# Biases in one bf16 pass, expert products summed in PSUM, and the causal select on GpSimd, in a two-layer gated attention kernel

**Profile.** How to read it: one execution, slowest core, us unless ns; L and a number is a source line. 1 busy time by engine, 2 the same in 40 slices (tenths; PEclk the granted TensorE clock), 3 DMA queues, 4 the chain that set the end, 5 groups by cost and what they waited for, 6 DMA issues and landing times.

```text
span 2502.1 us, 33769 instructions
## 1 busy us (share of the span) xinstructions
PE 2274.8 (91%) x12106; PEld 879.4 (35%) x12106; DVE 1823.8 (73%) x3556; ACT 1186.7 (47%) x1298; POOL 149.6 (6%) x121
## 2 busy tenths in 40 slices
PE   5678999998989999999988889849999999999898
PEld 3443333333332333333333344322333333332455
DVE  6479888887778888888877442658988988984222
ACT  2314555553435666666634412012666666668111
POOL 3330000000210000000000001020000000000000
PEclk8879999999999999999989855866999999999899
DMA  6855040502123004040102102035004004000100
GB/s 223 211 186 69 2 69 2 69 2 43 39 43 64 2 6 65 2 69 1 51 8 54 35 17 67 28 101 79 2 2 65 5 4 66 2 2 1 38 17 17
DMA packets 96644, 114.32 MB, mean 46 GB/s; under 512 B 11803, under 2 KB 80290, under 8 KB 96106
## 3 DMA queue, kind: packets, MB, share of 16 engines
q1 hardware_dynamic: 95722, 110.38, 20.9%
q0 software_dynamic: 768, 1.84, 0.3%
HBM read 69.39 MB, written 43.06 MB: 45 GB/s over the span
## 4 chain that ended last, share of the span: by engine, by line
PE 77%; DVE 16%; issue 3%; DMA 1%; ACT 1%; SPq 1%; POOL 1%; POOLq 0%; DVEq 0%; ACTq 0%
PE ps L1265 21%; PE ps L1245 18%; PE ps L1298 16%; DVE mxb L1686 7%; PE ps L1180 4%; PE ps L1412 3%; PE ps L1181 3%; PE ps L1421 2%; PE ps L1187 2%; PE ps L1363 1%; PE ps L1170 1%; PE ps L1275 1%; PE ps L1128 1%; PE ps L1136 1%; DMA scr_v<-arena 1%
## 5 line engine op out<-in xcount | busy, mean ns | idle before, releaser
L1686 DVE TENSOR_REDUCE mxb<-ps 128x1 f32<-128x512 f32 (+4 forms) x2304 | 1352.6, 646 | 137.6 <-PE ps L1245 116.8
L973 ACT ACTIVATE arena<-ps 128x1024 f32<-128x1024 f32 (+4 forms) x1152 | 1078.0, 986 | 781.7 <-PE ps L1298 646.0
L1245 PE MATMUL ps<-arena 96*128 96x512 bf16 (+2 forms) x2688 | 783.3, 347 | 82.1 <-DVE mxb L1686 57.9
L1298 PE MATMUL ps<-arena 99*128 99x512 bf16 (+3 forms) x2304 | 665.7, 374 | 6.3 <-DMA arena<-scr_m 5.7
L1265 PE MATMUL ps<-arena 128*32 128x512 f32 (+4 forms) x4608 | 600.3, 593 | 1.2 <-ACT arena L973 1.2
L1245 PEld LDWEIGHTS ps<-arena 96*128 96x128 bf16 x2688 | 216.5, 98 | 702.1 <-issue 592.2
L1298 PEld LDWEIGHTS ps<-arena 99*128 99x128 bf16 (+1 forms) x2304 | 217.3, 99 | 233.1 <-ACT arena L973 30.8
L1265 PEld LDWEIGHTS ps<-arena 128*32 128x32 f32 (+1 forms) x4608 | 91.0, 108 | 193.8 <-issue 171.2
L790 POOL TENSOR_TENSOR rs<-ve,mhalf 128x4 f32<-128x4 f32 x33 | 33.5, 1015 | 1364.1 <-DVE ve L1595 1223.4
L1412 PE MATMUL ps<-xT,arena 128*128 128x512 f32 x192 | 85.7, 607 | 1.2 <-ACT xT L914 1.2
L1714 DVE COPY accS<-ps 128x512 f32<-128x512 f32 x48 | 33.0, 688 | 39.2 <-PE ps L1265 37.9
(11 more groups left out here) (211 smaller groups left out, 1438.2 us busy)
## 6 DMA issues: line engine op xcount, KB each, us to landing
arena<-scr_k SPq DMA_DIRECT2D x72, 256.0 KB, 8.3
arena<-scr_q SPq DMA_DIRECT2D x60, 256.0 KB, 12.8
scr_v<-arena SPq DMA_DIRECT2D x12, 1024.0 KB, 5.4
arena<-scr_v SPq DMA_DIRECT2D x12, 1024.0 KB, 16.5
scr_k<-arena SPq DMA_DIRECT2D x36, 256.0 KB, 3.1
scr_q<-arena SPq DMA_DIRECT2D x36, 256.0 KB, 2.1
arena<-scr_q SPq DMA_DIRECT2D x48, 64.0 KB, 2.3
scr_m<-mparts SPq DMA_DIRECT2D x144, 4.0 KB, 1.4
```

The costliest lines, as they stand in the source:

```text
L973: act.activation(probs[2 * (s % 2) + pair][0:kn, :, c0:CH], ps[0:kn, 2 * pair:2 * pair + 2, c0:CH], ACT.Exp, scale=scales[plan.units[u][0] ...
L1245: mm = pe.matmul(ps[:, b, at:at + n], sq[0:QROWS, j, q0:q0 + P], sk[0:QROWS, j, kb * CH:kb * CH + n], start=True, stop=not masked)
L1298: mm = pe.matmul(ps[0:kn, j, c0:CH], sk[0:QROWS + 3, j, kt * P:kt * P + kn], sq[0:QROWS + 3, j, qc * CH + c0:qc * CH + CH], start=True, st ...
L1686: dve.tensor_reduce(dst, ps[:, b, 0:nj * n].rearrange("p (j n) -> p j n", j=nj), AX.X, ALU.max).then_inc(ring_free, 1)
```

**Starting point.**

- time, median of 3: 2498.55 us (2496.87 to 2505.02)
- profiled execution, its own time and its span: 2504.23 us, 2502.1 us
- busy: TensorE, VectorE, ScalarE, GpSimd: 2274.8 (91%), 1823.8 (73%), 1186.7 (47%), 149.6 us (6%)
- chain of waits: TensorE, VectorE: 77%, 16%
- stage between attention 2 and 3 (1380 to 1690 us): TensorE, VectorE busy, granted clock: 248.19 us, 141.12 us, 0.72
- 620 to 820 us, with the B1 pieces: TensorE, VectorE busy, granted clock: 180.98 us, 152.34 us, 0.97

**Task.**

```python
x = x + tanh(g_xattn[0]) * xattn(ln(x), ctx)       # L0: causal self-attention (1), cross attention (2), dense layer
x = x + tanh(g_ffn[0]) * moe(ln(x))                # L0: shared expert for all rows, 8 experts for 512 rows
x = x + tanh(g_xattn[1]) * cross(ln(x), ctx)       # L1: attention 3, with biases
x = x + tanh(g_ffn[1]) * ffn(ln(x))                # L1: dequantised gated feed-forward

def xattn(i, c):
    a = relu(mha(i, i, i, causal) @ Wo1 + bo1);  a = ln(i + a) * g1 + b1
    c = relu(mha(c, c, a) @ Wo2 + bo2);          c = ln(c + c) * g2 + b2
    return ln(c + relu(c @ Wf + bf)) * g3 + b3

def moe(x):
    sh = ln(silu(x @ sw1.T + sb1) * (x @ sw2.T + sb2)) * s_ln_g + s_ln_b
    shared = sh @ sw3.T + sb3
    xm = x[index]                                   # 512 rows
    top = argmax(sigmoid(xm @ eg_w.T + eg_b) + exp_bias)
    w = softmax([shared score, score of top])
    h1, h2 = xm @ ew1[e].T + eb1[e], xm @ ew2[e].T + eb2[e]
    z = ln(silu(h1) * h2) * sel_ln_g + sel_ln_b
    out = z @ ew3[top].T + eb3[top]
    return shared.at[index].set(shared[index] * w[0] + out * w[1])
```

**Change tried.** The six bias rows are split by GpSimd into three bf16 parts, one to a partition, and added with one bf16 product against three rows of ones. The masking products of causal steps are left out; GpSimd instead sets the masked probabilities to zero after the exponential. The list MOE gets another order. An expert's biases are gathered from memory by index in place of a product with the one-hot rows. For the second expert products each expert's hidden rows are masked by its one-hot row, which is spread over the partitions by a bf16 product, and the eight products are summed in PSUM, in two halves of two row tiles. The Q3 pieces have two sets of buffers, and ScalarE forms the high part of the queries. In the diff, "..." marks what is left out.

```diff
...
-MOE = (both("SH_t", 0) + both("B2_o", 3) + both("SH_up", 0) + both("B2_wo", 3) + both("SH_t", 1) + [("SH_norm", 0)]
-       + both("B2_norm1", 3) + [("SH_h", 0)] + both("B2_h", 3) + both("SH_up", 1) + both("B2_wf", 3)
-       + both("SH_dn", 0) + [("SH_norm", 1)] + both("B2_norm2", 3) + [("SH_h", 1)] + both("SH_t", 2)
-       + both("B2_norm3", 3) + both("SH_up", 2) + both("SH_dn", 1) + [("G_h",), ("SH_norm", 2), ("SH_h", 2)]
-       + both("SH_t", 3) + [("G_x",)] + both("XG_t") + [("GATE",)] + both("SH_up", 3) + both("SH_dn", 2) + [("OH_t",)]
-       + [("EB", r) for r in range(R)] + [("GATE2",)] + four("EU", 0) + [("SH_norm", 3)] + four("EU", 1)
-       + [("E_mul", 0), ("SH_h", 3)] + four("EU", 2) + [("E_mul", 1)] + both("SH_dn", 3) + [("G_s",)] + four("EU", 3)
-       + [("E_mul", 2), ("E_mul", 3), ("E_norm",), ("E_h",)] + four("ED", 0) + [("E_sw",)]
-       + [i for r in range(1, R) for i in four("ED", r) + [("E_out", r - 1)]] + [("E_out", R - 1)]
-       + [("Q3_stats", 0), ("Q3_norm", 0)] + both("Q3_x", 0)
-       + [i for c in range(1, NC) for i in [("Q3_stats", c)] + both("Q3_q", c - 1) + [("Q3_norm", c)] + both("Q3_x", c)]
-       + both("Q3_q", NC - 1))
-MOE_NO_ENTRY = ("B2_norm1", "B2_norm2", "B2_norm3", "SH_norm", "G_h", "G_x", "G_s", "GATE2", "E_mul", "E_norm", "E_sw",
-                "E_out", "Q3_stats", "Q3_norm")
+MOE = (both("B2_o", 3) + both("SH_t", 0) + both("B2_wo", 3) + both("SH_up", 0) + both("B2_norm1", 3) + both("B2_h", 3)
+       + both("SH_t", 1) + [("SH_norm", 0)] + both("B2_wf", 3) + [("SH_h", 0)] + both("B2_norm2", 3) + [("SH_up", 1, 0)]
+       + both("B2_norm3", 3) + [("SH_up", 1, 1)] + both("SH_dn", 0) + both("SH_t", 2) + [("SH_norm", 1), ("G_h",)]
+       + both("SH_up", 2) + both("SH_t", 3) + [("SH_norm", 2)] + both("SH_up", 3) + [("SH_h", 1)] + both("SH_dn", 1)
+       + both("XG_t") + [("GATE",), ("G_b",)] + four("EU", 0) + [("SH_h", 2)] + four("EU", 1) + [("OH_t",)]
+       + both("SH_dn", 2) + [("SH_norm", 3), ("GATE2",), ("G_x",), ("E_bias", 0), ("E_bias", 1)] + four("EU", 2)
+       + [("SH_h", 3), ("E_mul", 0), ("E_mul", 1), ("E_bias", 2)] + [("OB", e) for e in range(NE // 2)] + both("SH_dn", 3)
+       + [("G_s",), ("EU", 3, 0), ("EU", 3, 1), ("E_norm", 0), ("E_mul", 2)] + [("OB", e) for e in range(NE // 2, NE)]
+       + [("EU", 3, 2), ("EU", 3, 3), ("E_bias", 3), ("E_h", 0)] + [("E_mul", 3)] + [("E_mask", 0, e) for e in range(NE)]
+       + [("ED", 0), ("ED", 1), ("E_norm", 1), ("E_h", 1)] + [("E_mask", 1, e) for e in range(NE)]
+       + [("E_sw",), ("E_out", 0), ("E_out", 1), ("ED", 2), ("ED", 3), ("E_out", 2), ("E_out", 3)]
+       + [("Q3_norm", 0)] + both("Q3_x", 0)
+       + [i for c in range(NC) for i in ([("Q3_norm", c + 1)] if c < NC - 1 else []) + both("Q3_q", c)
+          + (both("Q3_x", c + 1) if c < NC - 1 else [])])
...
+        bias_names = ("bo2", "bf", "sb12", "sb3", "bo1", "bo3")
+        bias_in_of = {n: (("wq1", "wk1", "wv1")[i // 2], i % 2) for i, n in enumerate(bias_names)}
+        bias3 = sb("bias3", [3, len(bias_names), E], BF16)
+        bias_row = {n: bias3[:, i, :] for i, n in enumerate(bias_names)}
...
-        ones = sb("ones", [1, P])
+        ones = sb("ones", [3, P], BF16)
...
+        masked = [[region(256 * (NE * h + e), (2 * P,)) for e in range(NE)] for h in range(2)]
...
+            def bias_parts():
+
+                made = sem("bias_step")
+                pool.tensor_scalar(bias_keep[:, 0:1], identf[0:3, 0:1], -1.0, 1.0, ALU.mult, ALU.add).then_inc(made, 1)
+                pool.tensor_copy(bias_keep[:, 1:2], identf[0:3, 2:3]).then_inc(made, 1)
+                pool.wait_ge(made, START + 2)
+                pool.wait_ge(sem("bias_in"), START + 16 * len(bias_names))
+                n = 2
+                for i, w in enumerate(("wq1", "wk1", "wv1")):
+                    b, part, minus = wt[w][0:3, :, :], bias3[:, 2 * i:2 * i + 2, :], z2[0:3, 0:2, :]
+                    for k in range(2):
+                        pool.tensor_copy(part, b).then_inc(made, 1)
+                        pool.wait_ge(made, START + n + 1)
+                        pool.tensor_scalar(minus, part, bias_keep[:, k:k + 1], None, ALU.mult).then_inc(made, 1)
+                        pool.wait_ge(made, START + n + 2)
+                        pool.tensor_tensor(b, b, minus, ALU.subtract).then_inc(made, 1)
+                        pool.wait_ge(made, START + n + 3)
+                        n += 3
+                    pool.tensor_copy(part, b).then_inc(sem("bias_made"), 1)
...
+            def cut_future(s):
+
+                c0 = plan.steps[s][2]
+                for pair in range(2):
+                    part = probs[2 * (s % 2) + pair][:, :, c0:c0 + P]
+                    pool.wait_ge(sem("exp_1"), START + 2 * s + pair + 1)
+                    pool.affine_select(out=part, in_=part, compare_op=ALU.is_ge, fill=0.0, base=0,
+                                       pattern=[[0, 2], [1, P]], channel_multiplier=-1).then_inc(sem("causal_cut"), 1)
+
+            for s in range(len(plan.steps)):
+                if on_diagonal(plan, s):
+                    cut_future(s)
...
+                elif item[0] == "G_b":
+                    pool.wait_ge(sem("expert_at"), START + 1)
+                    for r in range(R):
+                        pool.indirect_dma_start(bsel[:, r, :], None, A["eb"],
+                                                bass.IndirectOffsetOnAxis(ap=expert_at[:, r:r + 1], axis=0),
+                                                bounds_check=NE - 1, oob_is_err=False).then_inc(sem("bg_in"), 16)
...
+            def take_expert_row(e):
+                b = bank(("OB", e))
+                act.wait_ge(sem("h2_B2"), START + 2 * NC)
+                to_sbuf(of_expert[e], ps[:, b, :])
...
+            def take_q3_rows(c, cc):
+                to_sbuf(xTq[c % 2][:, cc, :], ps[:, bank(("Q3_x", c, cc)), :])
...
             def split_q3(c, oc):
+                b = bank(("Q3_q", c, oc))
+                if c > 1:
+                    act.wait_ge(sem("q3_out"), START + 48 * (c - 1))
+                act.activation(q3_parts[c % 2][0][:, oc, :], ps[:, b, :], ACT.Identity, bias=bias_col["bq3"][:, oc:oc + 1])\
+                   .then_inc(sem("q3_hi"), 1)
...
+                    if on_diagonal(plan, s):
+                        pe.wait_ge(sem("causal_cut"), START + 2 * plan.cuts[s])
...
-                            if diag:
-                                mm = pe.matmul(ps[:, j, c0:c0 + P], identb[:, :], mask_kq[:, :],
-                                               start=False, stop=True)
+                                           start=True, stop=True)
...
-            def expert_bias(ring, r):
-                if r == 0:
-                    pe.wait_ge(ew_in, START + 48)
+            def expert_row_of(ring, e):
+
+                if e == 0:
                     empty(pe, ring, ("OH_t",))
-                b = enter(ring, ("EB", r))
-                pe.matmul(ps[:, b, :], ohT[:, r, :], eb[0:NE, :], start=True, stop=True).then_inc(sem("ring_full_M"), 1)
+                b = enter(ring, ("OB", e))
+                pe.matmul(ps[:, b, :], expert_row[:, e, :], ohT[:, :, :].rearrange("e r p -> e (r p)"), start=True,
+                          stop=True).then_inc(sem("ring_full_M"), 1)
 
...
-            def expert_down(ring, r, n):
-                if (r, n) == (0, 0):
-                    empty(pe, ring, ("E_h",))
-                b = enter(ring, ("ED", r, n))
-                pe.matmul(ps[:, b, :], xT[:, 0, r * P:(r + 1) * P], ew3[:, n * 512:(n + 1) * 512], start=True,
-                          stop=True).then_inc(sem("ring_full_M"), 1)
+            def expert_down(ring, r):
+
+                if r % 2:
+                    return
+                h = r // 2
+                b = [enter(ring, ("ED", r + k)) for k in range(2)]
+                turns = [(e, k) for e in range(NE) for k in range(2)] if h == 0 else \
+                        [(e, k) for k in range(2) for e in range(NE)]
+                for e, k in turns:
+                    pe.wait_ge(sem("masked"), START + NE * h + e + 1)
+                    mm = pe.matmul(ps[:, b[k], 0:E], masked[h][e][:, k * P:(k + 1) * P], ew3[:, e * E:(e + 1) * E],
+                                   start=(e == 0), stop=(e == NE - 1))
+                    if e == NE - 1:
+                        mm.then_inc(sem("ring_full_M"), 1)
 
...
-            def norm_expert(ring):
-                dve.wait_ge(ln_rstd, START + ln_n("E", 0) + 1)
-                scale_shift(hs[:, :, 0:HF], hs[:, :, 0:HF], 0, rows["elg"][:, 0:HF], rows["elb"][:, 0:HF], None, 1)
-                scale_shift(hs[:, :, 0:HF], hs[:, :, 0:HF], 1, rows["elg"][:, 0:HF], rows["elb"][:, 0:HF],
-                            sem("hidden_moe"), 1)
-
-            def pick_down(ring, r, n):
-                b = full(dve, ring, ("ED", r, n))
-                for e in (2 * n, 2 * n + 1):
```

(126 more changed lines are left out.)

85 lines of the change are left out of this document (38 added, 47 removed).

**Forecast.** TensorE was taken to bound the kernel nearly everywhere (91% busy, 77% of the chain of waits). Terms of 53 + 16 + 13 + 8 sum to 90 us; with some waits coming back, 2413 us was forecast, range 2380 to 2455.

**Effect.** Change in run time: -4.4%.

The changed kernel takes 2389.05 us (median of 4, 2386.36 to 2397.26) against 2500.62 us of the kernel before (median of 4); the ratio is 0.9559, with a 95% interval of 0.9529 to 0.9589. The forecast was 2413 us, 2380 to 2455.

The account below looks back on a forecast made before the run.

Parts of the forecast that it names:

- The biases: Float32 bias products, 0.62 us or 1.15 us each, become one bf16 pass of 0.12 or 0.24 us: 53 us.
- The clock: Shared expert's part: lower clock used as a price, 32 bias products there giving back 29 us.
- The experts' second products: From these to the query stage's first turn, 36 us: VectorE's 32 picks become 16 masks, half moves ahead, 12 us less.
- The experts' float32 bias rows: In the experts' part, these rows leave the chain of waits: 4 us.
- The query stage: Chunks repeat every 12 us, TensorE works about 8.4 us in each; two buffers close the gap: 13 us in all.
- The masks: Causal steps: 256 mask products of some 0.06 us leave TensorE, 15 us; 8 us counted because of GpSimd's select.
- The feared wait of the value products behind the select: Strongest way to slower: select adds 1.5 us or more to each of 64 diagonal steps; about 2520 us; no chance given.
- the 40 biases inside the attentions: Inside the attentions, these could give 20 us; 12 counted because VectorE holds parts of that stretch.
- the last output projection: Its 16 bias products, made one bf16 pass each, give back 8 us.
- B2's last chunk: Attention 2's last chunk: its 8 bias products give back 4 us.

**Why the prediction was right, and where it was not.**

The time, 2389.05 us, lies in the range of 2380 to 2455 us, 24 us below the 2413 us named as likeliest. The main cause of the 112 us is the stage between attention 2 and attention 3, which became 82.1 us shorter in the profiled executions (338.5 to 256.4 us), and most of that is TensorE's clock. TensorE was busy at the lower of its two clock levels for 170.1 us of that stage before and for 70.6 us after; with half of that as the cost of the level (an estimate: a pair of tile products takes 2.01 us there and 1.06 at full clock), the clock gave about 50 us. Another 15 us are work that went, the biases above all, and 18 us idle time of TensorE (63.3 to 45.6 us). Of those 50 us the prediction's sum held only what the lower clock added to the bias products themselves; that its 90 us came near to the measured 112 is in part luck, since the terms for the experts, the queries and the masks were too large. Point by point:

**The biases, forecast 53 us: about the right size, in part by luck.** The prediction read a bias product's 0.62 us (1.15 us at the lower clock) as its own passes and let one bf16 pass take 0.12 us. The reading is wrong by what the product's few weight rows cost. With the float32 passes kept in the old kernel, and only the weight block filled up from one row to 128 with zeros, the bias takes 0.43 us and the pair of tile products next to it 0.86 in place of 1.06: TensorE lost about 0.2 us at each of the two changes between a full block and a block of one row. In one bf16 pass of three rows the changes are still there: the bias takes 0.21 us and not 0.12, and its neighbours still 1.06. The weight loads show where it arises: between full blocks a load started 0.11 to 0.22 us ahead of its product, into and out of the three-row block only together with it. So a row tile takes 1.27 us where it took 1.68, a gain of 0.41 us in place of 0.50; the passes are 0.32 us of it (with full blocks, 1.30 us in four float32 passes, 0.98 us in one bf16 pass). Filled up to 128 rows, the bf16 products bring the changed kernel to 2374.81 us.

The Trainium skill, "TensorEngine Tiling (Array Packing)", section Key Properties, states that changing the tiling mode drains TensorE. The 0.3 us for each row tile and these weight loads would fit it, but no row of a profile names the mode: that a product of few rows is such a change is not shown.

In the time, the bf16 biases alone took the old kernel to 2440.63 us, 60 us less, and the float32 biases with full blocks to 2443.32 us, 57 us less. But of the 45 us by which the bf16 biases alone shortened the stage, an estimated 35 us are clock that came back and 14 us work (and TensorE idled 4 us more). The forecast of 53 us had counted only the bias products themselves, part of them at the lower clock's price.

**The clock, in the prediction only as a price.** The prediction took the lower clock as given in the shared expert's part and priced biases at it. In the kernel before the clock fell to 0.50 behind a gap (TensorE busy 1.39 of 7.2 us) and stayed at 0.50 to 0.55 up to 1553 us and beyond, so that every pair of tile products there took 2.01 us in place of 1.06; getting that back was not in the sum. A mean clock m over d us means 2(1 - m)d us at the lower level: of the shared expert's part, from its first turns to the gates, 102 us before (124 us at 0.59), 10 us after (61 us at 0.92).

**The new order, forecast nothing beyond the expert and query terms.** With the float32 single-row biases put back, the changed kernel's stage is still 58.0 us shorter than before; with the bf16 biases alone the old one's is 45.4 us shorter. Together that would be 103.4 us, and 82.1 us are measured: 21 us are counted twice. In these traces the overlap is in the clock: half of TensorE's busy time at the lower level fell by 35 us with the biases alone, by 42 us with all but the biases, and by 50 us, not 77, with both, while work and idle time came out 6 us better together than added up. The size of the overlap is not known well, since these are single executions: in the median times the two alone gave 60 and 58 us and both together 112, which leaves only about 7 us.

What of the order does it, its denser work or the shorter gaps, stays open: the order was not taken apart. TensorE's idle time in the stage fell by 18 us with the new order and the expert and query parts that came with it, whatever the biases, and not at all with the biases alone. Behind the gap at which the clock fell, TensorE did 3.67 us of turns before the first products in the new order and 1.97 us in the old one; whether that matters was not tested. Open, too, is why the clock of the kernel before did not return while TensorE was busy 24.78 of 24.80 us; single-row biases alone do not keep it down, since in the new order it returned with them in place.

**The experts' second products, forecast 12 us: 2 us.** From the first of them to the last scatter it was 25.3 us before (1607.49 to 1632.78) and is 23.5 us after (1517.59 to 1541.06). The forecast was that VectorE's 32 picks shrink to 16 masks and that half of the work moves ahead. The picks did set the end of this part before: the chain of waits goes from 6.96 us of products to VectorE's picks and new rows and stays there up to the last scatters (L1844 the shared rows, L1850 the last of the new rows).

```profile
1607.49 6.96 PE ps L1378 x12
...
1614.49 0.89 DVE arena L1844 x3
...
1630.23 0.50 DVE arena L1850
```

The picks are gone, but the half did not move ahead, and other work took their place. The timeline of the kernel after shows it (L1454 second products, L1441 the turn of the second half, L1918 masks, L1927 to L1935 the shared rows, L1941 the new rows, L921 the scatters):

```profile
1517.59 9.96 PE L1454 MATMUL ps<-arena 128*128 128x256 f32 x32 [3.25 <-DVE arena L1918]
...
1527.38 0.38 PE L1441 MATMUL ps<-identf,arena 128*128 128x128 f32 x2
...
1528.22 1.43 DVE L1918 TENSOR_TENSOR arena<-xT,z 128x256 f32<-128x256 f32 x4 [7.25 <-ACT xT L1040]
1528.79 7.14 PE L1454 MATMUL ps<-arena 128*128 128x256 f32 x32 [1.02 <-DVE arena L1918]
...
1531.04 1.13 DVE L1927 TENSOR_SCALAR arena<-arena,small 128x256 f32<-128x256 f32 x4
1532.21 1.67 DVE L1930 SCALAR_TENSOR_TENSOR arena<-arena,small 128x256 f32<-128x256 f32 x4
1533.91 1.67 DVE L1935 SCALAR_TENSOR_TENSOR arena<-arena,tg 128x256 f32<-128x256 f32 x4
1535.62 1.01 DVE L1941 SCALAR_TENSOR_TENSOR arena<-ps,small,arena 128x256 f32<-128x256 f32 x2
...
1537.13 1.05 POOL L921 DMA_INDIRECT scr_y<-arena,scatter_at  x1 [19.09 <-DVE rec L1944]
...
1541.06 0.98 POOL L921 DMA_INDIRECT scr_y<-arena,scatter_at  x1 [0.30 <-issue]
```

The turn of the second half stands behind the first half's 9.96 us of products, and VectorE idles 7.25 us for it; then 4.5 us of VectorE's work on the shared rows come before the new rows of either half. So the chain of waits now holds the first half's 9.96 us (its first 5.7 us at the lower clock, 0.50), then 8 us of VectorE's masks, shared rows and new rows, beside which TensorE works the second half, and then the four scatters in a row, 3.9 us from the first's start to the last's. Before, the scatters were spread over the part.

**The experts' float32 bias rows, forecast 4 us: 5 us.** Their products stood in the chain of the kernel before for 7.16 us, at the lower clock (0.50); the bf16 products that spread the one-hot rows stand in that of the kernel after for 0.96 us twice.

**The query stage, forecast 13 us: 9 us.** From the last scatter to the first finished unit of attention 3 it was 135.2 us and is 126.2 us. The forecast took every chunk at 12 us; from one chunk's query products to the next it was 12.0, 10.3 and 10.2 us, and is 8.9, 9.1 and 7.4 us.

**The masks, forecast 8 us: 5 us.** Over the first twelve causal units the kernel gains 5.6 us, and nothing with the masks put back on TensorE. About 3 us more went to the split of the biases, which GpSimd does between its selects. The feared wait of the value products behind the select came to 1.7 us in all, a single wait, a select taking 0.41 us.

**Outside the stage** the biases gave 8.0 us in the stretch with the B1 pieces, 9.9 us in that with the B2 pieces of chunks 0 to 2, and 6.2 us behind attention 3, 24 us together, where the forecast had 20: 12 for the 40 biases inside the attentions, which gave 17.9 (0.45 us each, so VectorE held back little or nothing), and 8 for the last output projection. Its 4 us for B2's last chunk belong to the stage.

**What to carry to other kernels.**

When a small product stands between full ones, price it by the distance between the full ones and not by its own row: here a bias with one weight row cost 0.82 us in each row tile (1.68 against 0.86 us of tile products) where one bf16 pass of a full, zero-padded block costs 0.11. Where a stage shows half the clock, the sum needs a term for the clock coming back, priced at every product in the stage, and not only the changed products at the lower rate. Two changes that both bring the clock back are not to be added up: in the traces here, 42 and 35 us of clock became 50.

**What the runs showed of the hardware.**

- Four float32 passes with a 128-row weight block (1.30 us from row tile to row tile) cost TensorE hardly more than one bf16 pass with a three-row block (1.27 us); with 128 rows the bf16 pass came to 0.98 us.
- Between blocks of 128 rows TensorE's weight load started 0.11 to 0.22 us ahead of its own product; into and out of a block of three rows it started only together with it.
- The granted clock stayed at 0.50 for 24.8 us in which TensorE was busy for 24.78 us, in the kernel before. Filling up the bias products' weight rows with zeros (0.78 in the shared expert's part), or another order of nearly the same work (0.83), raised it.
